# Expert weight preparation moved to other steps, and the pair inversion placed behind the down steps

### Which function is being tuned?

```python
x = hidden_states.reshape(-1, H)                       # 2048 rows of 512, after a layer norm
scores = softmax(x @ gate_w.T)
topk_w, topk_idx = top_k(scores, 2)                    # two of eight experts, weights made to sum to 1
h = einsum('th,ehi->eti', x, w1)                       # 352 wide
g = einsum('th,ehi->eti', x, w3)
y_all = einsum('eti,eih->eth', silu(h) * g, w2)
y = sum(y_all[topk_idx, tok] * topk_w[..., None], axis=1)
shared = silu(x @ sw1) * (x @ sw3) @ sw2               # 704 wide
return y + shared
```

### Which lines change?

- The sixteen squares were at steps 4 (seven) and 5 (nine) of period 0. Now two are at step 4, five at step 5, and three each at steps 6, 7 and 8. In step 5 they stand ahead of the tanh on ScalarE, where they stood behind it; in steps 6 to 8 they stand behind the norm (`normed`) of step 6, as before.
- The splits were two each in periods 1 and 2 and twelve in period 3. Now five each are in periods 1 and 2, at steps 1 to 5, and six in period 3. The low halves of steps 1 to 3 of periods 1 and 2 are made by VectorE, those of steps 4 and 5 by GpSimd. In period 3 GpSimd makes four (seven before) and VectorE two (five before).
- The inverting products, which followed up step 5 and down steps 6 and 7, follow down steps 6, 7 and 8. The tables that rest on them (`place_pairs`) are made in VectorE's step 6 and not 7, and the first gathered rows are turned in step 9 and not 8.

```diff
-        SQUARES = [(0, s) for s in (4, 4, 4, 4, 4, 4, 4, 5, 5, 5, 5, 5, 5, 5, 5, 5)]
+        SQUARES = [(0, s) for s in (4, 4, 5, 5, 5, 5, 5, 6, 6, 6, 7, 7, 7, 8, 8, 8)]
...
-        SPLITS = [(1, 4), (1, 5), (2, 4), (2, 5)] + [(3, s) for s in (0, 1, 2, 3, 4, 5, 5, 6, 6, 7, 8, 8)]
+        SPLITS = [(b, s) for b in (1, 2) for s in (1, 2, 3, 4, 5)] + [(3, s) for s in (0, 1, 2, 3, 6, 7)]
...
-        BESIDE_JOIN, BESIDE_Z = {2: 0, 3: 2}, {2: 1, 3: 3}
+        BESIDE_JOIN, BESIDE_Z = {2: 3, 3: 8}, {2: 4, 3: 9}
...
         def on_pool(g):
 
             b, s = SPLITS[g]
-            return b < B - 1 or s < SC
+            return s >= 4 if b < B - 1 else s < SC
...
-        INV_USED = {5: range(0, 8), 6: range(8, 16), 7: range(16, SLOTS * TT)}
+        INV_USED = {6: range(0, 9), 7: range(9, 20), 8: range(20, SLOTS * TT)}
...
                         if s == 5:
+                            for n in squares_at(b, s):
+                                square_expert(n)
                             tanh(b + 1)
                         if s == 6:
                             normed(b + 1)
-                    for g in squares_at(b, s):
-                        square_expert(g)
+                    if s != 5:
+                        for n in squares_at(b, s):
+                            square_expert(n)
...
-                        if b == B - 1 and s == 7:
+                        if b == B - 1 and s == SC:
                             place_pairs()
...
-                        if s == STEPS - 2:
+                        if s == STEPS - 1:
                             turn_rows(0, 0)
```

### What does the profiler show before the change?

How to read it: one execution, slowest core, us unless ns; L and a number is a source line. 1 busy time by engine, 2 the same in 40 slices (tenths; PEclk the granted TensorE clock), 3 DMA queues, 4 the chain that set the end, 5 groups by cost and what they waited for, 6 DMA issues and landing times.

```text
span 626.5 us, 9668 instructions
## 1 busy us (share of the span) xinstructions
PE 556.2 (89%) x2796; PEld 308.1 (49%) x2797; DVE 338.4 (54%) x816; ACT 233.2 (37%) x432; POOL 230.5 (37%) x338
## 2 busy tenths in 40 slices
PE   7139998599999999898797999999999999999990
PEld 4027543154445444443463665665566566656650
DVE  2698788387898699769984232223222322222220
ACT  1871366873663474356412221122112211221110
POOL 3342332304152705425404244444344434443322
PEclk9559999799999999999699999999999999999995
DMA  7991104015002300420503444335434443444332
GB/s 250 370 377 57 68 18 138 1 48 172 1 1 89 113 0 2 156 72 7 178 37 108 134 80 84 72 67 82 84 68 69 81 84 67 70 81 84 50 47 38
DMA packets 32557, 56.47 MB, mean 90 GB/s; under 512 B 3721, under 2 KB 14217, under 8 KB 32529
## 3 DMA queue, kind: packets, MB, share of 16 engines
q0 software_dynamic: 8736, 20.45, 19.0%
q1 hardware_dynamic: 22208, 34.89, 16.1%
q10 hardware_dynamic: 1584, 0.79, 0.5%
HBM read 37.24 MB, written 18.87 MB: 90 GB/s over the span
## 4 chain that ended last, share of the span: by engine, by line
PE 67%; DVE 17%; ACT 5%; DMA 5%; issue 2%; POOL 1%; SPq 1%; POOLq 0%; ACTq 0%; DVEq 0%
PE ps L1386 22%; PE ps L1403 15%; PE ps L1291 11%; PE ps L1276 7%; PE ps L1281 4%; PE ps L1303 3%; DMA out<-room,ridx 2%; DVE junk L772 2%; DVE room L1056 2%; PE ps L1395 2%; DMA w_sb<-in_L_ffn_sw 2%; ACT w_sb L616 1%; PE ps L1226 1%; PE ps L1232 1%; DVE room L1057 1%
## 5 line engine op out<-in xcount | busy, mean ns | idle before, releaser
L1386 PE MATMUL ps<-w_sb,room 128*128 x936 | 146.0, 312 | 2.7 <-DVE room L1072 2.7
L1386 PEld LDWEIGHTS ps<-w_sb,room 128*128 128x128 f16 x936 | 91.1, 98 | 68.8 <-issue 24.6
L1403 PE MATMUL ps<-arena,room 128*128 (+1 forms) x234 | 106.8, 593 | 0.0
L525 POOL DMA_INDIRECT out<-room,ridx x39 | 62.5, 1602 | 117.4 <-issue 97.4
L1291 PE MATMUL ps<-sw_sb,arena 128*128 128x512 f32 x192 | 94.5, 633 | 8.5 <-DVE arena L936 8.5
L692 ACT ACTIVATE room<-ps,scl 128x352 f32<-128x352 f32 x39 | 21.6, 554 | 212.5 <-PE ps L1386 212.5
L1170 DVE SCALAR_TENSOR_TENSOR room<-ps,scl,room 128x352 f32<-128x352 f32 x39 | 22.8, 584 | 132.5 <-ACT room L692 132.5
L1276 PE MATMUL ps<-arena 128*128 128x512 f16 x352 | 81.6, 385 | 1.4 <-DVE arena L936 1.4
L1179 DVE TENSOR_SCALAR room<-ps,room 128x512 f32<-128x512 f32 x39 | 29.3, 750 | 66.7 <-PE ps L1403 41.5
L1291 PEld LDWEIGHTS ps<-sw_sb,arena 128*128 128x128 f32 x192 | 35.0, 197 | 59.4 <-issue 51.5
L1403 PEld LDWEIGHTS ps<-arena,room 128*128 128x128 f32 (+1 forms) x234 | 41.6, 191 | 37.8 <-issue 37.8
(11 more groups left out here) (198 smaller groups left out, 712.2 us busy)
## 6 DMA issues: line engine op xcount, KB each, us to landing
w_sb<-in_L_ffn_w SPq DMA_DIRECT2D x16, 704.0 KB, 7.3
out<-arena SPq DMA_DIRECT2D x17, 256.0 KB, 2.1
arena<-in_x SPq DMA_DIRECT2D x16, 256.0 KB, 6.3
z_rows<-room SPq DMA_DIRECT2D x4, 1024.0 KB, 5.5
arena<-in_L_ffn_w SPq DMA_DIRECT2D x8, 512.0 KB, 5.5
w_sb<-in_L_ffn_sw SPq DMA_DIRECT2D x2, 1280.0 KB, 8.4
arena<-in_L_ffn_w SPq DMA_DIRECT2D x8, 192.0 KB, 5.7
sw_sb<-in_L_ffn_sw SPq DMA_DIRECT2D x1, 1280.0 KB, 10.5
```

Of the source, the lines that this page charges most:

```text
L525: gp.indirect_dma_start(out=out[:], out_offset=bass.IndirectOffsetOnAxis(ap=ridx[par][:], axis=0), in_=ysb[par], in_offset=None, compute_o ...
L1386: ins = pe.matmul(bank(EH + 2 * par + a)[:, 0:FI], zgT[par][:, hz, k, :], w13_v[:, bass.ds(e + E * a, 1), k, hw, :].rearrange("p a i -> p ...
L1403: ins = pe.matmul(bank(EY + par), hgT[par][0:m, c, :], w2_v[0:m, bass.ds(e, 1), c, :].rearrange("p a n -> p (a n)"), start=(c == 0), stop= ...
```

### How fast was the old version?

| | |
|---|---|
| time, median of 3 runs | 627.11 us (626.55 to 628.15) |
| the profiled execution: its own time, its span | 628.36 us, 626.5 us |
| busy share: TensorE, VectorE, ScalarE, GpSimd | 89%, 54%, 37%, 37% |
| chain that ended last: TensorE, VectorE, ScalarE, DMA | 67%, 17%, 5%, 5% |
| longest wait of TensorE on `hidden` between 90 and 430 us | 6.9 us, in period 0 |

### What was expected?

The prediction took TensorE to set the pace of the periods, so moved work costs time only where a product waits for it. Squares +12, middle periods +13 and last period -7 gave +18 us, about 645 us, between 633 and 656.

### Faster or slower?

The kernel now needs 3.6% more time.

The changed kernel takes 649.93 us, median of 4 runs (647.91 to 651.57), against 627.04 us before: a ratio of 1.036, 95% interval 1.032 to 1.040. It is slower, as forecast, and the time lies inside the range given.

The account below looks back on a forecast made before the run.

Parts of the forecast that it names:

- Squares: Period 0: 6.9 us wait goes, nine squares delay period 1's opening copies 13.2 us, norm 3 us earlier; with clock +12 us.
- Middle periods: Periods 1 and 2: VectorE's low halves and their waits delay step 4's `hidden` 6.5 to 8 us; +13 us with clock.
- Last period: Period 3: two stretched VectorE operations go, fewer low halves precede the first gather, the inversion ends later; -7 us.
- The other side: Periods 0 to 3: squares finish before TensorE's turn, middle slack holds the splits; 613 us; chance of faster 0.07.

### Why was the prediction right?

**Main cause.** The kernel is 22.9 us slower because work of ScalarE and VectorE was moved into lists that TensorE waits for. Nine of the sixteen squares behind the norm of period 0 hold up ScalarE's copies of the turned rows, which open period 1: with only these nine put ahead of the norm the kernel took 635.90 us, 14.0 less than with the change. The low and high halves of steps 1 to 3 of the middle periods lengthen these by 6.9 and 8.7 us: with the splits put back, both periods returned to 60.8 and 57.7 us. The shorter last period, 7.1 us less, pays back a part.

**The sum.** The prediction added +12 us for the squares, +13 for the middle periods and -7 for the last one to +18; measured were +22.9. The profiles give 11.2 us (counted from 88 us, behind a start that differed by 1.5 us for no cause in the change), 15.6 and -7.1, and 1.1 us at the head of the routed stage, which the sum had at nothing.

**Squares.** The prediction had the wait of 6.9 us go, nine squares (14.2 us) stand ahead of the copies, the norm come 3 us earlier, and 2 us be lost to the clock: +12. This step held. Counted from 88 us, the norm came 4.6 us earlier and the copies 8.2 us later. The similarity products (the 8 that open the period), after 13.3 us of idle time, ran at the lower clock level and took 6.66 instead of 3.67 us; in four other profiles with this wait they lost 1.5 to 2.5 us. With the nine squares ahead of the norm, period 1 began 4.3 us earlier than in the kernel before, counted in the same way: the spread as such is no loss, its last nine places are.

**Middle periods.** The prediction had `hidden` of step 4 delayed by 6.5 to 8 us, 1.4 us of it free, and +6 and +5 us, +13 with the clock. Counted from the start of the period (its gate products), that operation ended 8.0 and 6.7 us later, the down products began 6.8 and 5.9 us later, and the two periods grew by 15.6 us; in period 2 the first down tile alone lost 2.7 us, at a granted clock of 0.74. The size was right, and so was the wait that each low half has for its high half (0.8 to 0.9 us in period 2, forecast 0.9). But the reason given, VectorE's own work and its waits for the high half, was only part of it. With the low half moved one step later, where its high half had long been written, the time did not change (649.85 us). The steps form a ring: halving on VectorE, count on ScalarE, high half on ScalarE, low half on VectorE, product. Only what leaves the ring counts: with the high half in the gap between ScalarE's two counts the step fell from 7.4 to 6.5 us and the time to 643.06 us.

**Last period.** The prediction had -7 from two stretched VectorE operations gone, two or three low halves fewer ahead of the first gather, and a loss from the inversion ending later; the period measured -7.1. That the two numbers agree so closely is in part luck, for the parts differ. The credit belongs to the splits that left the period: with the inversion put back and the splits as changed the period was 67.94 us, against 67.37 with the change and 74.49 before. Three stretched operations went, not two; at 2.17, 2.95 and 2.55 us, for 0.28 undisturbed, they account for 6.8 us of VectorE's time, and TensorE's two waits for VectorE at the inverting products, 6.5 us, are gone (with the inversion put back one of 2.3 us stands). The list of the rows to gather was ready 63.2 us into the period before, 58.2 with the change and 55.5 with the inversion put back. How much of this the stretches carry, and how much the two low halves that stood ahead of the tables before, was not tested apart. The inversion's move by itself was worth 0.6 us (the period took 67.26 to 67.37 us in four profiles with the inversion and the splits as changed), since the earlier row list met a last down tile in the way; with the old splits it went with a loss, 79.53 us against 74.49.

On the stretched operations the Trainium skill, "SBUF — State Buffer", section "Who interferes with whom", says that VectorE and GpSimd share a pair of ports that one of them holds for a whole instruction while the other is blocked. By the same section of the Trainium skill a VectorE operation with two SBUF inputs contends for that pair with a GpSimd instruction that reads SBUF, and a tensor_scalar does when it runs in a 2-port mode. The trace agrees for the first: in the kernel before, a VectorE TENSOR_TENSOR with both inputs in SBUF began at 286.11 us, beside a GpSimd low half from 285.98 to 288.84, and lasted 2.75 us; the one just ahead of the low half took 0.17 us. The three that went are TENSOR_SCALAR operations (the one at 301.03 us lasted 2.95 us beside a low half from 300.95 to 303.90); that they ran in a 2-port mode no run here shows.

**The other side.** The strongest way to a faster kernel was that ScalarE finishes the squares before TensorE reaches the turn and that the middle slack holds the splits, 613 us. Neither held: TensorE waited 13.3 us at the turn, and a slack of 1.4 us or less met a delay of 6.7 to 8.0 us.

**What stays open.** The four runs of the changed kernel lie up to 3.7 us apart. In two profiles with the same code in period 1 this period took 67.70 and 70.34 us: after waits of 2.54 us at the same product the clock fell in one at the last up product (3.50 for 1.90 us) and in the other at the first down tile (10.24 for 7.53 us, after a further wait of 3.87 us). That this is the whole spread was not shown.

### What carries over to other kernels?

Before work is put into an engine's idle time, see on which side of the next awaited operation that time lies: here 13.3 us lay free ahead of the norm, and the squares were put behind it. Where two engines pass a value back and forth, price the ring and not each engine's busy share; here a low half (1.68 us) moved within the ring gained nothing, and a high half (1.4 us) moved into a gap of it gained 6.9 us. A wait of the matrix engine can be paid twice, once idle and once in products at the lower clock: here 13.3 us at the turn and then 1.5 to 3.0 us more.

### What did the runs show of the hardware?

A wait of TensorE can cost it clock as well, but not the same amount each time and not always at the same place. After 12.9 to 13.3 us at the turn to period 1, the next 8 products took 5.12 to 6.66 us in five profiles, instead of 3.67 in the kernel before. In the changed kernel, 16 products after a wait of 4.73 us took 10.14 us, at a granted clock of 0.74, and as many after a wait of 2.27 us took 7.53 us, at 1.00. After 2.54 us the products right behind the wait were slow in one profile (3.50 us) and not in another (1.90 us).

A GpSimd low half of 2.9 us held up a VectorE operation that began after it for nearly its whole length: six operations of up to 0.3 us took 2.17 to 2.95 us in the last period of the kernel before, and three in that of the changed kernel, where GpSimd makes three low halves fewer.
